# Grouped convolution as a two-phase filter on even and odd tokens

**Profile.** The page is one execution under the profiler, slowest core; times in us unless marked ns, Lnnn a source line. Parts: engine busy times, 40 slices in busy tenths (PEclk is TensorE's granted clock), DMA queues, the critical chain, the costliest instruction groups (busy, mean ns, idle before and its releaser), DMA issues.

```text
span 2956.4 us, 36590 instructions; the slowest of 8 cores (2949.9 to 2956.4 us)
## 1 busy us (share of the span) xinstructions
PE 2906.6 (98%) x13592; PEld 1317.2 (45%) x13592; DVE 1168.9 (40%) x1484; ACT 536.1 (18%) x837; POOL 266.5 (9%) x470
## 2 busy tenths in 40 slices
PE   6999999999999999999999999999999999999999
PEld 3444444444444444444444444444444444444444
DVE  3366232443333633333323662224434435344312
ACT  3325201111111111111123341011111111111100
POOL 1000100001111000001001011000000000000010
PEclk9999999999999999999999999999999999999999
DMA  7544844456777755557544457444555556555552
GB/s 149 85 79 72 130 112 90 67 87 113 115 115 119 126 93 95 93 94 216 132 104 83 75 86 122 127 73 68 91 91 91 91 97 110 91 91 91 91 185 86
DMA packets 108125, 305.07 MB, mean 103 GB/s; under 512 B 11440, under 2 KB 19248, under 8 KB 107696
## 3 DMA queue, kind: packets, MB, share of 16 engines
q0 software_dynamic: 75552, 243.36, 49.6%
q1 hardware_dynamic: 32400, 59.37, 6.4%
HBM read 504.60 MB, written 33.03 MB: 182 GB/s over the span
## 4 chain that ended last, share of the span: by engine, by line
PE 90%; DVE 3%; DVEq 3%; DMA 2%; issue 1%; ACT 1%; SPq 0%; ACTq 0%
PE bk L679 51%; PE bk L615 10%; PE bk L739 7%; PE bk L548 7%; PE bk L633 4%; PE bk L666 4%; PE bk L650 4%; PE bk L576 3%; DVE ab L1044 1%; DVEq L1043 1%; ACT stg L896 1%; DMA ab<-x 1%; DVEq L1006 1%; DVE ab L1046 1%; DMA ab<-c 0%
## 5 line engine op out<-in xcount | busy, mean ns | idle before, releaser
L679 PE MATMUL bk<-ab 128*128 128x512 bf16 x7168 | 1553.0, 380 | 8.2 <-DVE ab L1094 8.0
L679 PEld LDWEIGHTS bk<-ab 128*128 128x128 bf16 x7168 | 702.3, 98 | 858.2 <-issue 16.1
L615 PE MATMUL bk<-ab 128*128 128x512 bf16 x2048 | 447.5, 381 | 3.4 <-DVE ab L1053 2.0
L906 ACT ACTIVATE ab<-af,params_s 128x512 bf16<-128x512 f32 x196 | 141.5, 722 | 1070.2 <-DVE af L1128 599.8
L615 PEld LDWEIGHTS bk<-ab 128*128 128x128 bf16 x2048 | 200.3, 98 | 250.3 <-issue 13.1
L548 PE MATMUL bk<-ab 128*128 128x512 bf16 x1024 | 226.8, 382 | 2.2 <-ACT ab L833 1.3
L739 PE MATMUL bk<-ab 128*128 128x512 bf16 x1024 | 223.0, 379 | 1.5 <-ACT ab L833 1.2
L1053 DVE SCALAR_TENSOR_TENSOR ab<-bk,params_s,stg 128x512 bf16<-128x512 f32 x128 | 93.8, 749 | 219.4 <-PE bk L615 177.1
L896 ACT ACTIVATE stg<-bk,params_s 128x512 bf16<-128x512 f32 x128 | 85.0, 682 | 428.9 <-PE bk L615 428.8
L548 PEld LDWEIGHTS bk<-ab 128*128 128x128 bf16 x1024 | 100.6, 99 | 124.1 <-issue 5.9
L739 PEld LDWEIGHTS bk<-ab 128*128 128x128 bf16 x1024 | 99.9, 98 | 121.6 <-issue 3.0
(11 more groups left out here) (75 smaller groups left out, 1521.8 us busy)
## 6 DMA issues: line engine op xcount, KB each, us to landing
ab<-h1T POOLq DMA_DIRECT2D x128, 512.0 KB, 6.1
ab<-h2T POOLq DMA_DIRECT2D x128, 512.0 KB, 5.5
ab<-w12T POOLq DMA_DIRECT2D x64, 512.0 KB, 5.2
ab<-inprojT POOLq DMA_DIRECT2D x32, 512.0 KB, 11.0
ab<-w3b POOLq DMA_DIRECT2D x32, 512.0 KB, 10.8
ab<-x SPq DMA_DIRECT2D x17, 512.0 KB, 9.6
ab<-convP POOLq DMA_DIRECT2D x16, 512.0 KB, 9.7
af<-x SPq DMA_DIRECT2D x32, 256.0 KB, 3.4
```

What stands on the lines that cost most here:

```text
L615: ins = tensor.matmul(bk[bank][:, :], pan[:, w, k, :], xn(k, t), start=(k == 0), stop=(k == HC - 1))
L679: ins = tensor.matmul(bk[bank][:, :], wpan(s, 16)[:, k, :], src(k), start=(k == 0), stop=(k == 15))
L906: scalar.activation(dst, src, AF.Gelu, bias=0.0, scale=params[:, base + mm:base + mm + 1]).then_inc(inc, 1)
```

**Old kernel.**

| | before |
|---|---|
| median time | 2959.89 us |
| the profiled execution's own time | 2957.92 us |
| its span on the slowest core | 2956.4 us |
| TensorE busy | 2906.6 us, 98% of the span |
| VectorE busy | 1168.9 us, 40% |
| ScalarE busy | 536.1 us, 18% |
| chain that ended last | TensorE 90%, VectorE 3%, its queue 3%, DMA 2%, issue 1%, ScalarE 1% |

**Reference program.**

```python
xn = _layernorm(x, axis=-1)
# attention-like part, per token: H = 1024, I = 2048, K = 4 taps, G = 8 groups
p = xn @ in_proj_w.T
h, gate = p[..., :I], silu(p[..., I:])
conv = conv1d(h, conv_w, padding=(K - 1, 0), groups=G) + conv_b      # causal, along the tokens
h = conv * gate
hn = layernorm(h, ln_g, ln_b)
m = silu(hn @ fc_w.T + fc_b) @ cproj_w.T + cproj_b
attn = (m + h) @ out_w.T
# feed-forward part, D_HID = 4096
f = silu(xn @ w1.T * s1) * (xn @ w2.T * s2)
f = gelu(f @ h1.T * sh1)
f = gelu(f @ h2.T * sh2)
out = x + attn + f @ w3.T * s3
```

**Patch.** The tokens of each pass are put in another order by the host, all even ones first and then all odd ones, so that each half of 512 holds one phase. The convolution of a chunk becomes three banks of four matmuls: taps 0 and 2 on the odd phase, taps 1 and 3 on the even phase, and sums of two taps on sums of neighbours of the two phases; VectorE forms both sums ahead and combines the banks behind. ScalarE copies the first of these banks, with the column of the token before it in front. Squares and their sums run one group later. The banks of the convolution are 4 to 7, apart from the projection's. The channel-sum product stands behind the third panel, and two more panels stand ahead of `fc`. Besides, in step 16 of the square layers the products P2, P5, P6 come in this order, with VectorE's work of steps 15 and 16 reordered; two of the first x tiles are loaded from ScalarE's queue; one ScalarE instruction with Ln is placed at the start; and the copies of w3 to bf16 begin earlier. The diff, cut:

```diff
-NA = 12
-LN_PER_PANEL = (0,) + (3,) * 10 + (2,)
+NA = 14
+LN_PER_PANEL = (0, 0, 0) + (3,) * 10 + (2,)
+
+
+QUAD_ORDER = ("P6", "P5", "P2", "P7", "P1 of the next", "P4", "P3")
+QUAD_ORDER_16 = ("P2", "P5", "P6", "P7", "P1 of the next", "P4", "P3")
...
-    return 4 * (0 if m == 0 else (m - 1) % 2) + col
+    return 4 * (m % 2 if m < 3 else (m - 1) % 2) + col
...
+
+    PART = 2 + NT
+
     def hring(ch):
-        return A1 + (ch % 4) * 1028
+        return A1 + (ch % 4) * 3 * PART
+
+    def csum(g):
+        return el(A2 + 4096 + (g % 2) * 1024, 1024)
+
+    def odd_row(oc):
+        return el32((A2 + 6144, A1 + 12 * PART)[oc % 2], PART)
 
     def sil(ch, t):
         return el(A2 + (ch % 4) * T + t * NT, NT)
...
-                    gpsimd.wait_ge(t_a, 96 * (p + 1))
+                    gpsimd.wait_ge(t_cv, 48 * (p + 1))
+            if p == 0:
+                for i in range(4):
+                    copy_w3(i)
...
-                if p == 0 and j < 18:
-                    i = j - 2
-                    gpsimd.dma_start(out=w3b_d[2 * i:2 * i + 2], in_=w3_d[2 * i:2 * i + 2]).then_inc(d_w3c, 16)
+                if p == 0 and j < 14:
+                    copy_w3(j + 2)
...
-        for i in range(9):
+        for i in (0, 2, 4, 5, 6, 7, 8):
...
+            if s >= 2:
+                tensor.wait_ge(a_col, s - 1)
+            if s < 8:
+                pan = wslot(li % 8).rearrange("p (c k m) -> p c k m", c=2, k=HC)
+                for ch in range(2):
+                    for k in range(HC):
+                        ins = tensor.matmul(bk[3][:, ch * 4:ch * 4 + 4], pan[:, ch, k, :], xnh[:, k * 4:k * 4 + 4],
+                                            start=(k == 0), stop=(k == HC - 1))
+            if s >= 1:
+                lc = 3 * (s - 1) + 2
+                tensor.wait_ge(d_w[lc % 8], ring_count(0, lc))
+                pan = wslot(lc % 8).rearrange("p (c i k m) -> p c i k m", c=2, i=2, k=KTAP)
+                for ch in range(2):
+                    for q in range(4):
+                        icl, j = divmod(q, 2)
+                        base = hring(2 * (s - 1) + icl) + PART + j
+                        ins = tensor.matmul(bk[3][:, 8 + ch:9 + ch], pan[:, ch, icl, 2 * j, :], el(base, 1),
+                                            start=(q == 0), stop=(q == 3))
             ins.then_inc(t_halo, 1)
 
-        def conv(p, g, c):
-            ch, t = divmod(c, 2)
+        def conv(p, g, ch):
+            oc = 2 * g + ch
             li = 3 * g + 2
-            n = conv_tile(g, c)
-            if c == 0:
+            if ch == 0:
                 tensor.wait_ge(d_w[li % 8], ring_count(p, li))
                 tensor.wait_ge(a_halo, 8 * p + g + 1)
-            tile_bank_free(p, n)
+                tensor.wait_ge(v_hsum, 16 * p + 2 * g + 2)
+                tensor.wait_ge(v_csum, 8 * p + g + 1)
             pan = wslot(li % 8).rearrange("p (c i k m) -> p c i k m", c=2, i=2, k=KTAP)
-            for q in range(2 * KTAP):
-                icl, k = divmod(q, KTAP)
-                base = hring(2 * g + icl) + t * NT + 1 + k
-                ins = tensor.matmul(bk[n % 3][:, :], pan[:, ch, icl, k, :], el(base, NT),
-                                    start=(q == 0), stop=(q == 2 * KTAP - 1))
-            ins.then_inc(t_a, 1)
+            both = csum(g).rearrange("p (c i j m) -> p c i j m", c=2, i=2, j=2)
+
+            def taps(out, weights, part, first, n):
+                for q in range(4):
+                    icl, j = divmod(q, 2)
+                    base = hring(2 * g + icl) + part * PART + first + j
+                    ins = tensor.matmul(out, weights(icl, j), el(base, n), start=(q == 0), stop=(q == 3))
+                return ins
+
+            def bank(r):
+                return bk[4 + (3 * oc + r) % 4][:, :]
+
+            if oc >= 2:
+                tensor.wait_ge(v_c2, 16 * p + oc - 1)
+            elif p > 0:
+                tensor.wait_ge(v_w3, 16 * p)
+            taps(bank(0), lambda icl, j: pan[:, ch, icl, 2 * j, :], 1, 1, NT).then_inc(t_cv, 1)
+            if oc >= 1:
+                tensor.wait_ge(a_odd, 16 * p + oc)
+            taps(bank(1), lambda icl, j: pan[:, ch, icl, 2 * j + 1, :], 0, 1, NT).then_inc(t_cv, 1)
+            if oc >= 1:
+                tensor.wait_ge(v_c0, 16 * p + oc)
+            taps(bank(2), lambda icl, j: both[:, ch, icl, j, :], 2, 1, NT).then_inc(t_cv, 1)
...
                 bank = panel_bank(m, col)
                 if m == 0:
                     if col < 3:
-                        tensor.wait_ge(v_conv, 32 * p + 29 + col + 1)
+                        tensor.wait_ge(a_a, 64 * p + 61 + (2 + col) % 3 + 1)
                     elif p == 0:
-                        tensor.wait_ge(a_halo, 8)
-                elif m == 2:
+                        tensor.wait_ge(a_col, 8)
+                elif m == 4:
                     tensor.wait_ge(v_var, 2 * (p + 1))
                 elif m in (NA, NA + 1):
                     tensor.wait_ge(v_att, 16 * p + (8 if m == NA else 12) + col + 1)
                 elif m == 31:
                     tensor.wait_ge(v_hh, 64 * p + (60, 59, 60, 62)[col])
                 elif m == 1:
-                    tensor.wait_ge(v_hh, 64 * p + t + 1)
+                    tensor.wait_ge(v_c2, 16 * (p + 1))
+                elif m == 3:
+                    tensor.wait_ge(v_hh, 64 * p + 2 * 2 + t + 1)
                 else:
                     tensor.wait_ge(v_hh, 64 * p + 2 * (m - 2) + t + 1)
                 for k in range(HC):
...
             if j == 16:
-                tensor.wait_ge(a_c21, g)
-            product(p, j, "P2", WW, lambda k: act_in(layer, 1, k))
+                p2(p, j)
+                p5(p, j)
+                p6(p, j)
+            else:
+                p6(p, j)
+                p5(p, j)
+                p2(p, j)
...
                         if p == 0 and s == 0 and i == 4:
                             pass
                         in_proj(p, s, i)
-                    if p == 0:
-                        halo(s)
+                if p == 0:
+                    halo(s)
                 if s >= 1:
-                    for c in range(4):
-                        conv(p, s - 1, c)
-            panel(p, 0)
-            stats(p)
-            for m in range(1, NA):
+                    for ch in range(2):
+                        conv(p, s - 1, ch)
+            for m in range(NA):
                 panel(p, m)
+                if m == 2:
+                    stats(p)
             for f in range(16):
                 fc(p, f)
             for c in range(32):
...
+        def odd_out(p, oc):
+            ps = bk[4 + (3 * oc) % 4]
+            scalar.wait_ge(t_cv, 48 * p + 3 * oc + 1)
+            if oc >= 2:
+                scalar.wait_ge(v_c0, 16 * p + oc - 1)
+            if p == 0:
+                scalar.activation(plast[:, oc:oc + 1], ps[:, 511:512], AF.Copy, bias=0.0, scale=1.0)
+            before = pprev if p == 0 else plast
+            scalar.activation(odd_row(oc)[:, 0:1], before[:, oc:oc + 1], AF.Copy, bias=0.0, scale=1.0)
+            scalar.activation(odd_row(oc)[:, 1:1 + NT], ps[:, :], AF.Copy, bias=0.0, scale=1.0).then_inc(a_odd, 1)
 
...
             else:
                 gelu(tq(T2, 15, 16), row(3), layer, m, a_c12)
 
+        for i in (1, 3):
+            scalar.dma_start(out=xstage(0, i), in_=x_d[HALO + i * 128:HALO + i * 128 + 128, :]).then_inc(d_x[i], 16)
+        scalar.wait_ge(d_consts, 16)
+        scalar.activation(statr[:, 8:9], consts[:, 2:3], AF.Ln, bias=EPS, scale=1.0)
         rstd(0, 0)
         for i in range(9):
             if i < 8:
                     for i in range(8):
                         in_proj_out(p, s, i)
                     halo_out(p, s)
+                if p == 0 and s >= 1:
+                    scalar.wait_ge(t_halo, s + 1)
+                    scalar.activation(pprev[:, 2 * s - 2:2 * s], bk[3][:, 8:10], AF.Copy, bias=0.0,
+                                      scale=1.0).then_inc(a_col, 1)
+                    scalar.drain()
                 if s >= 1:
-                    squares(p, s - 1)
+                    odd_out(p, 2 * s - 2)
+                    odd_out(p, 2 * s - 1)
+                if s >= 2:
+                    squares(p, s - 2)
             panel_silu(p, 0)
+            squares(p, 7)
+            panel_silu(p, 1)
+            panel_silu(p, 2)
             ln_rstd(p)
             i = 0
-            for m in range(1, NA):
+            for m in range(3, NA):
                 panel_silu(p, m)
                 for _ in range(LN_PER_PANEL[m]):
                     ln_affine(p, i)
...
             vector.tensor_scalar(xnt(idx), xstage(p, i), statmv[:, 2 * i:2 * i + 1], statr[:, i:i + 1],
                                  ALU.subtract, ALU.mult).then_inc(v_norm, 1)
 
-        def conv_out(p, g, c):
-            ch, t = divmod(c, 2)
+        def even_odd_sums(p, g):
+            for ch in range(2):
+                ic = 2 * g + ch
```

(186 more changed lines are left out.)

26 lines of the change are left out of this document (9 added, 17 removed).

**Predicted.** TensorE, working 98% of the span, was taken to bound the kernel. 2960 - 28 (matmuls) - 8 (switch) - 2 (start) + 5 (group waits) + 8 (pass ends) + 2 (halo, copies) = 2937 us, 8 in 10 between 2922 and 2951.

**Outcome.** Run time went down by 0.71%.

The changed kernel takes 2938.2 to 2939.2 us, the kernel before 2959.4 to 2959.9 us: ratio 0.9929, with an interval of 0.9909 to 0.9948, so some 21 us or 0.7% faster. (The medians of several sets of runs hold executions in which one die had a lower clock; every time given here is of undisturbed executions.) The forecast was 2937 us.

What follows compares the result with a forecast made beforehand.

Steps and rivals of the forecast that it cites:

- The ends of the passes: Convolutions 6 and 7 back to back: 8 us stall, 2 us at channel sums; net some 4 us worse per pass, 8 us.
- the waits in the groups: TensorE waits perhaps 0.3 us for VectorE's added work in each of 16 convolution groups; 5 us added.
- the extra columns: Extra halo columns and copies for the changed convolution; 2 us added.
- the layer switch: Between the two square layers, putting three late-needed products first frees nearly all of TensorE's 8.0 us wait for VectorE's sums.
- The convolution's matmuls: Convolution falls from 512 matmuls to 384; 128 fewer at 0.221 us each save 28 us, all on the path.
- The start: Loading x tiles on a second queue may return 2 us of the 21.9 us at the start.
- The strongest way to the other side: VectorE and ScalarE's chain costs TensorE 2.5 us per group, not 0.3, and lowers its clock; about 2975 us.

**Why the prediction was right.**

The time was within 2 us of the forecast, in part by luck. The forecast's terms add up to 23 us less; the measured times are 21 us apart and the two profiled executions, by which the terms are judged here, 19.2 us. The ends of the passes cost 10 us more than forecast; against that the waits in the groups and the extra columns cost 5 us less and the layer switch gave 3 us more.

**The convolution's matmuls, put at 28 us: right.** 128 matmuls fewer at 0.2159 us are 27.6 us; a steady group went from 6.92 us for 32 to 5.19 us for 24.

**Waits in every group, put at 5 us, and extra halo columns and copies, put at 2 us: some 2 us in all.** In pass 1 a group of 24 matmuls takes 5.19 us, 24 times 0.2159 us is 5.18 us. In pass 0 it takes 5.32 us, and 0.2 us more for the extra halo columns, together some 2 us. VectorE's sums, copies and combinations all fit while a projection of 13.8 us lies between two convolutions.

**The ends of the passes, put at 8 us net: the mechanism was right, 18 us were measured.** This is the main cause of why 27.6 us of work removed, with 11 us from the layer switch, became 21 us. Behind the last projection two convolutions, three panels (32 matmuls each) and the channel sums follow, and there VectorE's row of work sets the pace. The change gives it three more operations of 0.69 us for each of the last four chunks, 8.3 us in a pass, and puts eight sums ahead of the last bank. TensorE stalled 6.5 us at that bank. From the last projection to `fc` the changed kernel lost 8.8 us (pass 1) and 9.0 us (pass 0) more than the kernel before, 18 us in all. Moving the eight sums behind the last group alone gave 5 us back (2933 us), taking the three operations down to one column in the last two groups gave 8 us (2929 us), both gave 13 us (2924 us), each measured against the kernel before on the same chip, and left 1.0 us of the 8.8 in pass 1. With the sums moved the stall vanished, and the wait at the channel sums grew from 3.1 to 7.8 us: the stall was the place where VectorE's lateness showed, not its source. The waits themselves were foreseen: from the start of convolution 6 to the end of the channel sums TensorE idled 10.4 us in pass 1, where the forecast had a stall of 8 us and 2 us at the sums, and 4.4 us in the kernel before, where it read 4.2 us. What was sized wrong is the netting to 4 us a pass: these waits alone make 6 us, and the slower matmuls behind the longer stall, which the forecast names ("with a clock loss behind it"), got no figure. Counted matmul by matmul over this stretch of pass 1, the kernel before lost 5.8 us (28.3 us for 104 matmuls of 0.2159 us) and the changed kernel 14.2 us (47.0 us for 152), 8.4 us more. Of the 14.2 us 3.8 are no waits, against 1.4 of the 5.8, and 2.9 of them lie right behind the stall: four matmuls in 1.9 us instead of 0.9 and the panel behind them in 8.8 us instead of 6.9. In pass 0 the granted clock was 0.83 over the 19 us with the stall and 0.78 over the 8.9 us behind it.

**The layer switch, put at 8 us: 11 us.** TensorE's waits for the sums of inputs, 8.0 us for both passes, went, and 2.2 us of others came, yet the square layers became 5.5 us shorter in each pass. The rest is the clock, which the forecast left out of this term. With the new order of this step put alone into the kernel before, that kernel took 8.3 us less (2951 us), and pass 1 had the whole 5.5 us. The windows around the switch in pass 0 and pass 1 (TensorE, its loads, VectorE, ScalarE, GpSimd busy, granted clock, DMA share and rate), before:

```profile
960.00:1020.00 60.00, 55.45 (x248) 24.45 (x247) 40.00 (x44) 7.46 (x11) 5.46 (x11) 0.97 0.77 136
2420.00:2480.00 60.00, 56.35 (x248) 24.81 (x247) 39.99 (x44) 7.81 (x12) 4.76 (x9) 0.94 0.58 112
```

and after:

```profile
960.00:1020.00 60.00, 58.92 (x274) 26.60 (x273) 41.10 (x46) 8.19 (x12) 5.28 (x10) 1.00 0.62 117
2410.00:2470.00 60.00, 58.92 (x274) 26.61 (x273) 41.10 (x46) 8.19 (x12) 5.29 (x10) 1.00 0.62 125
```

Behind the waits of 4.3 us in pass 0 and 3.6 us in pass 1 the clock fell for a while, to 0.97 and 0.94 over the 60 us; with a wait of 1.1 us in each it stayed at 1.00. The Trainium skill, "TensorE: Matmul & The Clock Gate", Part 1, says that an idle array is gated to half rate. The traces agree: behind the stall of 6.5 us in the convolution four matmuls took 0.47 us each beside 0.216 us, and in the square layers the longest took 634 ns before, beside 379 ns, and none over 379 ns after.

**The start, put at 2 us: 0.9 us.** The second queue did not bring the tiles sooner as a whole: the first tile's statistics began at 11.75 us instead of 7.67 us, and TensorE waited 22.3 us instead of 21.9 us. What of this is the second queue and what the instruction with Ln is not shown.

**Not foreseen: 1.2 us in pass 0 between fc and the square layers.** Four copies of w3 now stand ahead of `cproj`'s weights in GpSimd's queue. From 300 to 420 us those loads landed 23.5 us (median) after their issue, against 7.2 us before and 7.4 us in pass 1, which has no copies, and TensorE waited 1.0 us there. The profile puts this wait down to ScalarE, but in the run without the second operation of the inner layer norm to these weights (2.0 us); no run took the copies away alone, so this cause is likely and not shown.

The strongest way to the other side, a chain of VectorE and ScalarE of 2.5 us in every group, did not happen: the steady groups lost nothing in pass 1 and some 0.3 us each in pass 0.

**What to carry to other kernels.**

When matmuls are traded for elementwise work, price that work by stage: where it lies between long runs of other matmuls it may cost nothing, and behind the last of them half or more of it shows, here 4.1 us of 8.3 us and 4.2 us of 5.5 us in a pass, depending on the order in which the engine does it. A stall seen at one bank may only show that the engine is late; reordering moved most of this stall to the next wait, and taking work away removed it. A loss that the kernel before already shows must be counted matmul by matmul over the same stretch before it is set against a new one, with the slower matmuls behind each wait on both sides.

**What was not expected of the hardware.**

At the layer switch waits of 4.3 us (pass 0) and 3.6 us (pass 1) became 1.1 us, and the square layers became 5.5 us shorter in each pass: 2 to 3 us more than the waits, while the granted clock over the 60 us around the switch went from 0.97 and 0.94 to 1.00.

VectorE's additions of 512 f32 elements took 0.69 us whether one operand came from PSUM or both from SBUF. The Trainium skill, "VectorE: DVE Perf Modes", "Why PSUM operands drop a tier", puts f32 with a PSUM operand at the base rate; the traces agree, and show no further price for PSUM.

A pass of the inner layer norm is a loop between two engines: VectorE's six operations, the last of ScalarE's three and its gate, then VectorE again, 7.65 us a panel, where TensorE needs 6.91 us and neither of the two is full: from 251.14 to 281.72 us VectorE was busy 73% and ScalarE 47%.
